# Two transformer feed-forward layers around an attention on 8 cores: rows 4 to 7 of the first layer sorted by expert into 15 blocks through DRAM

### Which function is being tuned?

```python
def _L0_ffn_ref(x, Wg, W1, b1, Wo, bo):          # D = 128, H = 256, E = 8, TOP_K = 2
    gate_scores = softmax(einsum('btd,ed->bte', x, Wg))
    topk_val, topk_idx = top_k(gate_scores, 2)
    topk_val = topk_val / (topk_val.sum(-1, keepdims=True) + 1e-9)
    comb = (one_hot(topk_idx, E) * topk_val[..., None]).sum(-2)
    for e in range(E):
        h = einsum('btd,hd->bth', x, W1[e]) + b1[e]
        a, b = split(h, 2, axis=-1)
        out += (einsum('bth,dh->btd', a * sigmoid(b), Wo) + bo) * comb[..., e:e + 1]
    return out

x = x + 0.5 * ffn(layernorm(x))
x = x + attention(layernorm(x))    # causal, one head of 128, its own layer norm, then Wfc
x = x + 0.5 * ffn(layernorm(x))
```

### Which lines change?

The second layer (rows 8 to 11) and rows 0 to 3 stay as they are, 64 beats. The 32 beats of rows 4 to 7 are replaced. From the choice of experts of these 512 tokens the kernel computes on the chip, by two small groups of matmuls and ten small VectorE operations, a slot number for each of the 1,024 pairs of token and expert, so that the pairs of one expert fill whole blocks of 128. GpSimd scatters the normalised rows to DRAM by 8 indirect transfers, SyncE fetches them back as 15 blocks, TensorE transposes them, and each block is multiplied with one expert, whose place in the weights comes from a register. The products go to DRAM in four stores, and GpSimd gathers two rows for each token by 8 indirect transfers. ScalarE and VectorE then weigh and add these two. In the order of the beats the 15 blocks follow the 32 beats of rows 0 to 3; nearly the whole attention stands between the last block (beat 46) and the first beat of row 8 (beat 47). The weights are loaded once, not twice as wide, and the last column's rows are spread over the partitions by two matmuls for each expert.

```diff
-FIRST = [beat for e in range(E) for beat in [(r, e) for r in range(MACRO)] + FILL.get(e, [])]
-BEATS = FIRST + [(r, e) for r in range(MACRO, ROWS) for e in range(E) if (r, e) not in FIRST]
+SPARSE = [4, 5, 6, 7]
+SORTED = ROWS
+BLOCKS = 2 * len(SPARSE) + E - 1
+TURNED = [(lo, min(lo + 4, BLOCKS)) for lo in range(0, BLOCKS, 4)]
+FETCHES = [(0, 4), (4, 8), (8, BLOCKS)]
+KEEPS = [(0, 4), (4, 8), (8, 12), (12, BLOCKS)]
+BEAT_RUNS = [(0, 0, 1), (1, 0, 2), (0, 1, 2), (2, 0, 3), (0, 2, 4), (1, 2, 4), (0, 4, 5), (2, 3, 4), (3, 0, 3),
+             (1, 4, 5), (0, 5, 6), (3, 3, 4), (2, 4, 6), (3, 4, 6), (1, 5, 6), (0, 6, 7), (2, 6, 7), (3, 6, 7),
+             (1, 6, 7), (3, 7, 8), (0, 7, 8), (2, 7, 8), (1, 7, 8), (12, 0, 15), (8, 0, 3), (9, 0, 2), (10, 0, 4),
+             (9, 2, 4), (10, 4, 6), (8, 3, 4), (9, 4, 5), (10, 6, 7), (9, 5, 7), (11, 0, 1), (9, 7, 8), (10, 7, 8),
+             (8, 4, 5), (11, 1, 2), (8, 5, 6), (11, 2, 5), (8, 6, 8), (11, 5, 8)]
+BEATS = [(r, e) for r, lo, hi in BEAT_RUNS for e in range(lo, hi)]
...
 PE_STAGES = {
+    29: "sT 0",
+    31: "sT 1, sT 2, sT 3",
+    46: "gT 0, gT 1, gT 2, dn 0, dn 1, gT 3, dn 2, M, dn 3, aT 0, qv 0, aT 1, sc 0 0, qv 1, bw, sc 1 0, gT 4, gT 5, dn 4, dn 5, pT 0 0, pT 1 0, pv 0 0, gT 6, pv 1 0, aT 2, dn 6, gT 7, qv 2, dn 7, sc 2 0, aT 3, sc 2 1, qv 3, sc 3 0, aT 4, pT 2 0, yT 0, sc 3 1, pT 2 1, pv 2 0, pv 2 1, fc 0, qv 4, yT 1, pT 3 0, fc 1, pT 3 1, pv 3 0, yT 2, xT 3, pv 3 1, fc 2, xT 4",
...
 POOL_STAGES = {
+    0: "wl 2, scatter 1 3, scatter 0 3, wl 4, scatter 1 1, scatter 1 2",
+    1: "scatter 1 0, scatter 0 0, sub 7, scatter 0 2, scatter 0 1, wl 6",
+    2: "tile_sums 3 2, tile_sums 3 4, tile_sums 1 2, tile_sums 2 2, tile_sums 2 4, tile_sums 0 2",
+    3: "tile_sums 2 6, tile_sums 1 4, tile_sums 0 4, tile_sums 3 6, tile_sums 0 6, tile_sums 1 6",
+    4: "g_total 0, g_total 1, a_rs 0, a_rs 1, gather 1 1, gather 0 0",
+    5: "gather 1 0, gather 0 1, gather 1 2, gather 0 2, gather 0 3, gather 1 3",
...
@@ sync
-                sp.dma_start(w1_raw[:, e, :, :], w1_in[:, e, :, :]).then_inc(w1_done[e], 16)
+                sp.dma_start(w1_raw[:, e, :], w1_in[:, e, :]).then_inc(w1_done[e], 16)
...
+            sp.dma_start(x_slots.rearrange("(b p) d -> p b d", p=P), warm[:, None, 0:D].to_broadcast([P, BLOCKS, D])).then_inc(slots_clear, 16)
             sp.dma_start(params[:, :], params_in).then_inc(params_done, 16)
+            sp.wait_ge(sub_pool, len(SUB_POOL))
+            sp.wait_ge(scattered, 16 * 2 * len(SPARSE))
+            for n, (lo, hi) in enumerate(FETCHES):
+                sp.dma_start(x_sorted[:, lo:hi, :], x_slots[lo * P:hi * P, :].rearrange("(b p) d -> p b d", p=P)).then_inc(fetched[n], 16)
+            for n, (lo, hi) in enumerate(KEEPS):
+                sp.wait_ge(gated_done, beat_of(SORTED, hi - 1) + 1)
+                sp.dma_start(g_slots[lo * P:hi * P, :].rearrange("(b p) h -> p b h", p=P), g_sorted[:, lo:hi, :]).then_inc(kept[n], 16)
@@ gpsimd
+            def scatter(c, n):
+                wait.wait_ge(slots_clear, 16)
+                wait.wait_ge(slots_known, 1)
+                pool.indirect_dma_start(x_slots, bass.IndirectOffsetOnAxis(goes_to[:, c, n:n + 1], 0), xn[:, SPARSE[n], :], None)\
+                    .then_inc(scattered, 16)
+
+            def gather(c, n):
+                for done in kept:
+                    wait.wait_ge(done, 16)
+                pool.indirect_dma_start(g_two[:, n, c, :], None, g_slots, bass.IndirectOffsetOnAxis(goes_to[:, c, n:n + 1], 0))\
+                    .then_inc(gathered[n], 16)
@@ tensor
+            def sorted_experts(b):
+                n = BEATS[b][1]
+                to = h_bank[b % RING][:, :]
...
+                held = expert_at.pop(n)
+                at = bass.ds(pe.snap(held, donate=True, min_val=0, max_val=(E - 1) * H2), H2)
+                high_w, low_w = (w[:, :, :].rearrange("p e h -> p (e h)")[:, at] for w in (w1_h, w1_l))
+                ins = pe.matmul(to, sorted_part(xT_h, sT_h, n, n + 1)[:, 0, :], high_w, start=True, stop=False)
...
+                pe.matmul(to, sorted_part(xT_h, sT_h, n, n + 1)[:, 0, :], low_w, start=False, stop=False)
+                pe.matmul(to, sorted_part(xT_l, sT_l, n, n + 1)[:, 0, :], high_w, start=False, stop=True).then_inc(h_done, 1)
@@ scalar and vector
+            def first_part(n):
+                wait.wait_ge(comb_known, 1)
+                wait._wait_ge(act.activation(g_two[:, n, 0, :], g_two[:, n, 0, :], ACT.Copy, scale=comb_two[:, 0, n:n + 1]),
+                              gathered[n], 32).then_inc(first_done, 1)
...
+                if r in SPARSE:
+                    n = SPARSE.index(r)
+                    ins = dve.scalar_tensor_tensor(out=sum_of(r), in0=g_two[:, n, 1, :], scalar=comb_two[:, 1, n:n + 1],
+                                                   in1=g_two[:, n, 0, :], op0=ALU.mult, op1=ALU.add)
```

More of the change, by code:

```diff
@@ L22 @@
 U32 = mybir.dt.uint32
+I32 = mybir.dt.int32
 ALU = mybir.AluOpType
@@ L38 @@
 LN_EPS, TOPK_EPS, MASKED = 1e-05, 1e-09, -1e30
+SLOT_TILE = [0, 2, 4, 6]
+SLOT_KEYS = [2, 4, 6, 8]
+SLOT_ROW = [8, 9, 10, 11]
+SLOTS = len(SLOT_TILE)
+SHARED = 0
+ROWS = 12
+ROW_TILE = [0, 1, 2, 3, 4, 5, 6, 7, 0, 2, 4, 6]
 WG_AT = P
@@ L67 @@
 LAST_DVE = 2
[L68 to L71, removed]
+SUB_POOL = [1, 3, 5, 7]
+SUB_DVE = [e for e in range(E) if e not in SUB_POOL]
+LOW_POOL = [2, 4, 6]
 LOW_DVE = [e for e in range(E) if e not in LOW_POOL]
@@ L80, in tile_of, with nth_row, first_of, before @@
 def tile_of(r):
-    return r if r < TILES else 2 * (r - TILES)
+    return ROW_TILE[r]
+def nth_row(r):
+    return ORDER.index(r)
+def first_of(parts, n):
+    return next(k for k, (lo, hi) in enumerate(parts) if lo <= n < hi)
+def before(r, n):
+    return ORDER[nth_row(r) - n]
 def group_of(t):
@@ L102, in group_of_row @@
     return next(g for g, (lo, hi) in enumerate(FFN_GROUPS) if lo <= r < hi)
+TILES_OF = [[0, 1, 2, 3, 4, 5, 6, 7], [1, 0, 3, 2, 5, 4, 7, 6]]
+QV_ORDER = [(kind, t) for t in range(TILES) for kind in ("qv" if t in SLOT_TILE else "v")]
 def q_at(j):
-    return 3 * j
+    return QV_ORDER.index(("q", SLOT_TILE[j]))
 def v_at(t):
-    return t + t // 2 + 1
+    return QV_ORDER.index(("v", t))
 def qv_parts(a):
     lo, hi = KEY_GROUPS[a]
-    own = sum(t % 2 == 0 for t in range(lo, hi))
-    return hi - lo + own, v_at(lo) - (lo % 2 == 0)
@@ L123 @@
-FIRST_WEIGHED = [next(((r, e) for r, e in BEATS if lo <= r < hi and e >= RAW_E[r]), None) for lo, hi in FFN_GROUPS]
+    at = [n for n, (_, t) in enumerate(QV_ORDER) if lo <= t < hi]
+    return len(at), at[0]
 PE_STAGES = {
[L140 to L175, removed]
+    -1: "bc 3, bc 1, warm 1, bc 0, bc 4, warm 5, bc 2, warm 2, warm 0, xT 2, bc 5, xT 0, warm 3, lg 2, bc 6, lg 0, warm 4, xT 1, rank",
@@ L176 @@
+    52: "yT 3",
+    54: "fc 3",
+    60: "xT 6",
+    62: "lg 6",
+    78: "gT 9, warm_end 1, gT 10, gT 8, dn 9, dn 8, gT 11, dn 10, dn 11, warm_end 0, warm_end 2",
 }
 ACT_STAGES = {
[L179 to L213, removed]
@@ new lines @@
+    0: "wh 2",
+    2: "wh 4, sig 2, sig 0",
+    3: "sig 1",
+    4: "bc 7",
+    9: "wh 5",
+    11: "wh 6, raw 1 0",
+    14: "raw 1 2, raw 1 1, raw 2 3",
+    17: "wh 7",
+    18: "raw 2 2",
+    19: "raw 2 1",
+    21: "raw 0 0",
+    22: "raw 1 3",
+    24: "raw 0 3",
+    27: "raw 0 5, raw 1 5, sT 0",
+    29: "raw 0 2, raw 2 0",
+    30: "sT 2",
+    31: "raw 0 1, sT 1",
+    34: "raw 0 4, sT 3, raw 1 4",
+    46: "gT 0, gT 1, gT 2, gT 3, scaled, M, aT 0, qv 0, aT 1, consts, exp 0 0, qv 1, part 0, part 1, gT 4, gT 5, exp 1 0, pT 0 0, part 2, pT 1 0, gT 6, part 3, aT 2, gT 7, qv 2, aT 3, qv 3, exp 2 0, exp 2 1, aT 4, pT 2 0, yT 0, pT 2 1, exp 3 0, exp 3 1, yT 1, pT 3 0, pT 3 1, qv 4, xT 3, yT 2, xT 4",
@@ L230 @@
+    49: "xT 5, sig 4, sig 3",
+    51: "yT 3",
+    52: "sig 5",
+    56: "raw 10 2",
+    57: "raw 10 1, raw 10 3",
+    58: "raw 10 0",
+    60: "xT 6, raw 9 2",
+    61: "raw 9 1, raw 9 0, raw 9 3",
+    65: "bo 10",
+    66: "bo 8, raw 8 3",
+    67: "sig 6",
+    68: "raw 8 0",
+    69: "raw 8 1",
+    70: "raw 8 2",
+    72: "raw 8 5, raw 8 4",
+    74: "raw 11 0",
+    75: "raw 11 1, raw 8 6, raw 8 7",
+    78: "gT 9, gT 10, gT 8, bo 11, bo 9, gT 11",
 }
 DVE_STAGES = {
[63 rows of a table removed]
+    -1: "order, f_stat 0, lastl, wg_sub, f_stat 1, f_mean 0, f_mean 1, wl 1, f_norm 0, f_stat 2, f_mean 2, sub 0, sub 4, f_norm 2, sub 2, wl 0, wgl, xT 2, f_norm 1, xT 0, lg 2, top 2, below 2, places 2, choose 2, xT 1, rk0, lg 0, rk1, rk2, rk3, rk4, top 0, rk5, rk6, rk7",
@@ new lines @@
+    0: "rk8, lg 1",
+    1: "rk9, top 1, below 0, below 1, places 0",
+    2: "places 1",
+    3: "wl 3, w0 0",
+    6: "w0 1, w1 0, choose 0",
+    7: "w1 1, w2 0, choose 1, w3 0, w2 1, w3 1, bk0, w4 0, w4 1",
+    8: "sub 6",
+    9: "w5 0, w5 1, w6 0",
+    11: "wl 5, w6 1",
+    18: "bk1, resid 1",
+    20: "wl 7",
+    21: "w0 2",
+    22: "bk2",
+    27: "sT 0",
+    31: "sT 1",
+    33: "resid 3, sT 2",
+    34: "sT 3",
+    35: "g_total 2",
```

(155 more changed lines are left out.)

423 lines of the change are left out of this document (254 added, 169 removed), and 90 rows, old and new, of tables (BANK_USES, DVE_STAGES, POOL_STAGES).

### Where does the old version spend its time?

One profiled execution on the slowest core, in us unless ns is written; L12 is line 12 of the kernel. 1 busy time (PEld: TensorE's weight loads), 2 busy tenths in 40 slices (PEclk: granted clock), 3 DMA queues, 4 the chain that ended last, 5 costly groups with the idle time before them and its releaser, 6 DMA issues.

```text
span 125.1 us, 2022 instructions; the slowest of 8 cores (121.1 to 125.1 us)
## 1 busy us (share of the span) xinstructions
PE 112.0 (89%) x542; PEld 85.9 (69%) x542; DVE 98.9 (79%) x373; ACT 82.5 (66%) x223; POOL 77.6 (62%) x101
## 2 busy tenths in 40 slices
PE   4985587998199999999999989999999999999955
PEld 2553345776097888778988768778957888777643
DVE  0373899999963878999769979896975798899981
ACT  4032745789392486355799795579769988977660
POOL 3208695873729808996969645595440269896970
PEclk9999999999975699999999999999999999999999
DMA  3999996000000000000000000000000000000002
GB/s 73 232 238 298 330 321 247 4 0 5 3 0 0 0 0 0 0 3 0 8 0 0 0 0 0 0 5 0 0 3 0 3 5 0 0 0 0 0 0 84
DMA packets 2314, 5.83 MB, mean 47 GB/s; under 512 B 256, under 2 KB 1024, under 8 KB 2304
## 3 DMA queue, kind: packets, MB, share of 16 engines
q1 hardware_dynamic: 2304, 5.71, 15.7%
HBM read 5.45 MB, written 0.26 MB: 46 GB/s over the span
## 4 chain that ended last, share of the span: by engine, by line
PE 66%; DVE 18%; DMA 9%; ACT 2%; issue 2%; SPq 2%; ACTq 0%; DVEq 0%
PE h L880 16%; PE h L885 14%; PE h L884 14%; DMA ident_x<-x 9%; PE bank_U L854 3%; DVE gated L1078 3%; DVE xn L957 3%; DVE gated L1062 2%; DVE comb L1050 2%; PE bank_S L784 2%; DVE gated L1067 2%; SPq L525 1%; PE bank_T L784 1%; PE bank_G L831 1%; PE bank_U L831 1%
## 5 line engine op out<-in xcount | busy, mean ns | idle before, releaser
L880 PE MATMUL h<-w_h,xT_h 128*128 128x512 f32 x96 | 42.7, 444 | 7.1 <-DVE gated L1067 2.6
L724 ACT ACTIVATE gate<-h 128x256 f32<-128x256 f32 x96 | 35.0, 384 | 16.1 <-PE h L885 15.8
L591 POOL TENSOR_TENSOR gated<-gated 128x512 f32<-128x512 f32 x27 | 35.0, 1303 | 12.5 <-ACT gated L699 7.0
L885 PE MATMUL h<-w_h,xT_l 128*128 128x512 f32 x96 | 38.9, 405 | 0.0
L884 PE MATMUL h<-w_l,xT_h 128*128 128x512 f32 x96 | 38.8, 405 | 0.0
L1067 DVE SCALAR_TENSOR_TENSOR gated<-h,comb,gate 128x256 f32<-128x256 f32 x56 | 25.2, 474 | 5.0 <-ACT gate L724 4.8
L880 PEld LDWEIGHTS h<-w_h,xT_h 128*128 128x128 f32 x96 | 18.9, 197 | 14.5 <-DVE gated L1067 4.7
L885 PEld LDWEIGHTS h<-w_h,xT_l 128*128 128x128 f32 x96 | 18.6, 194 | 4.5
L884 PEld LDWEIGHTS h<-w_l,xT_h 128*128 128x128 f32 x96 | 18.7, 195 | 2.4
L699 ACT ACTIVATE gated<-gated,comb 128x256 f32<-128x256 f32 x34 | 16.0, 506 | 2.5 <-DVE comb_sum L1053 2.5
L1062 DVE TENSOR_TENSOR gated<-h,gate 128x256 f32<-128x256 f32 x40 | 15.5, 412 | 0.6 <-ACT gate L724 0.5
(11 more groups left out here) (217 smaller groups left out, 202.6 us busy)
## 6 DMA issues: line engine op xcount, KB each, us to landing
w_raw<-w SPq DMA_DIRECT2D x8, 512.0 KB, 10.8
params_rows<-params SPq DMA_DIRECT2D x1, 641.0 KB, 14.5
ident_x<-x SPq DMA_DIRECT2D x1, 256.0 KB, 13.4
out<-ident_x SPq DMA_DIRECT2D x4, 64.0 KB, 1.6
ident_x<-x SPq DMA_DIRECT2D x1, 200.0 KB, 2.7
ident_x<-x SPq DMA_DIRECT2D x1, 128.0 KB, 10.7
```

What stands on the lines that cost most here:

```text
L591: ins = pool.tensor_tensor(g[:, 0:2, :], g[:, 0:2, :], g[:, e:e + 2, :], ALU.add)
L724: wait._wait_ge(act.activation(gate[:, b % RING, :], h_bank[b % RING][:, H:2 * H], ACT.Sigmoid), h_done, b + 1).then_inc(gate_done, 1)
L880: ins = pe.matmul(to, xT_h[:, r, :], w1_h[:, e, :], start=True, stop=False)
L885: pe.matmul(to, xT_l[:, r, :], w1_h[:, e, :], start=False, stop=True).then_inc(h_done, 1)
```

### What were the times without the change?

| what | value |
|---|---|
| median of 3 runs | 126.69 us (125.68 to 128.15) |
| the profiled execution's own time | 126.69 us |
| span in its trace | 125.1 us on the slowest core, 121.1 to 125.1 us over the eight |
| PE busy | 112.0 us (89% of the span) |
| DVE busy | 98.9 us (79%) |
| ACT busy | 82.5 us (66%) |
| POOL busy | 77.6 us (62%) |
| chain that ended last | PE 66%, DVE 18%, DMA 9% of the span |
| moved by DMA | 5.83 MB, nearly all in the first 22 us |

### Faster or slower?

The kernel now needs 6.5% more time.

The changed kernel takes 135.49 us (median of 12 runs, 134.13 to 138.62) and the kernel before, beside it, 127.47 us (median of 12 runs). The ratio is 1.065, with a 95% interval of 1.058 to 1.073: slower, by some 8 us. Its profiled execution took 137.40 us and has a span of 135.8 us on the slowest core.

The account below looks back on a forecast made before the run. It took TensorE to bound the kernel wherever beats run. First beats end at 38 us, blocks 51, gathers 65, row 8 starts 79, last beat 104, end 114; the clock adds about 2. Predicted 115.5 us, range 106 to 128.

Parts of the forecast that it names:

- A beat costs 0.77 us, so 17 beats save 13 us: TensorE: a beat costs about 0.77 us at full clock, so taking away 17 of 96 beats saves 13 us.
- The low rates of 6 and 5 beats in 10 us: TensorE, 80 to 100 us of the kernel before: only 6 and 5 beats ran, as late tiles' attention shares the engine.
- Half the bytes of weights, so the 32 first beats are done by 38 us, not 46: Start: weight loads, landing 10.8 us after issue, limit it; halved from 512 KB, they let 32 beats finish by about 38 us.
- Fifteen blocks in 11 us: TensorE after the fetch and transposes: block 0 comes at 40 us and the fifteen blocks end at 51 us.
- 1 to 1.6 us for each indirect transfer: GpSimd: 8 scatters and 8 gathers, one behind the other, 1 to 1.6 us each, judged from a 64 KB store.
- The way back holds up tile 7 and so row 8: After the blocks: last store lands at 54 us, gathers at 65; then tile 7's attention, so row 8 starts near 79.
- Some 13 us with TensorE nearly idle: Tile 7 after the gathers: down projection, norm, keys, scores, softmax and values take some 13 us, TensorE nearly idle.
- Row 8's beats and the end take 35 us: From row 8 near 79 us: its 32 beats take 25 us to 104, and the end follows 10 us later, at 114.
- The way to the other side: Indirect transfers over 2.5 us each, both groups on the path, add 20 us or more: 134 us; slower by over 2%: 0.13.
- the 2 us that had been added for the clock: Whole kernel: the clock falling after idle stretches, as at 35 to 40 us (0.58 granted), adds about 2 us.

### Why was the prediction wrong?

The prediction was 115.5 us, 76% for a gain; the changed kernel takes 135.49 us, 6.5% more than the one before.

**The main cause.** The 17 beats (one row times one expert, three matmuls) that the change takes away cost next to nothing where they stood, and the change makes the attention start 18 us later. The beats lay over an attention chain (from the first finish, which is the addition that completes row 0 of the first layer, over norms, keys, scores, softmax, values and projection to the norm of row 8) that takes 32.3 us with them. With 16 such beats left out of the kernel before, the chain took 31.2 us and the kernel 0.991 (0.983 to 0.998) of its time; in the traces TensorE's part of the chain that ended last fell from 27.6 to 8.1 us, and VectorE and ScalarE, with 14.3 and 7.8 us, set the pace in its place. In the changed kernel the chain starts at 69.2 us and not at 51.0: 18.2 us later. It is 1.9 us longer, and 9.4 us come back behind row 8, whose beats now share TensorE with less attention. That is the 10.7 us between the two spans. Of the 18.2 us, 7.1 come before the last of the first 32 beats: the ranks, the small matmuls from which the slot numbers follow, stand ahead of the first one. The other 11.1 come behind it, where GpSimd sums rows 0 to 3 until 68.0 us and TensorE has the 15 blocks until 67.5.

Point by point:

1. **"A beat costs 0.77 us, so 17 beats save 13 us": wrong.** This was the reason given for a gain, though the sum that led to 115.5 us does not contain it. The rate was read from a stretch where mostly beats ran (13 in 10 us). From 51 to 83 us of the kernel before, PE is busy for 31.95 of 32.3 us, which looks like a bound; but with 16 beats less it is busy for 23.86 us of 31.2 and the stretch stays. A second path through VectorE and ScalarE was nearly as long. The low rates of 6 and 5 beats in 10 us between 80 and 100 us, which the prediction quoted, were a sign that beats and attention run mixed there: of 63 and 57 matmuls only 18 and 15 are of beats.

2. **"Half the bytes of weights, so the 32 first beats are done by 38 us, not 46": wrong by 16 us, and the term of the sum that missed most.** They were done at 54.0 us. The weights did land sooner, 7.2 us after issue and not 10.8. But TensorE works its list in order, and the change puts the transposes and the router of tiles 4 to 7 and the ranks ahead of beat 0. Tiles 4 to 7 landed at 12.2 us, the ranks' matmuls ran at 23.9, and the first beat at 25.8, not 9.4. From 20 to 25 us the granted clock was 0.50, the lower of its two levels (1.2 GHz), after an idle stretch from 12.9 to 16.1 us. The diff shows this order; the prediction did not follow it. Putting four beats ahead of the ranks did not help (139.9 us), since on the median core the ranks then came 4.4 us later and the last of the 32 beats 3.8 us later. All 32 beats early was not tried.

3. **"Fifteen blocks in 11 us": about right.** They took 13.5 us with their transposes, from 54.0 to 67.5 us. The scatters, thought to run from about 21 to 35 us, ran from 30.7 to 44.0, and the blocks waited for the beats ahead of them.

4. **"1 to 1.6 us for each indirect transfer": right.** GpSimd issued the gathers 1.25 us apart, and the scatters with some of its other work between; each instruction took 0.94 to 1.37 us. The eight gathers, from 73.4 to 83.3 us:

```profile
73.43 1.09 POOL L657 DMA_INDIRECT last_rows<-g_slots,goes_to  x1 [0.21 <-issue]
74.83 0.97 POOL L657 DMA_INDIRECT last_rows<-g_slots,goes_to  x1 [0.30 <-issue]
...
82.35 0.95 POOL L657 DMA_INDIRECT last_rows<-g_slots,goes_to  x1 [0.30 <-issue]
```

5. **"The way back holds up tile 7 and so row 8": true only for a little.** While the gathers ran, the attention of the first tiles went on: the first finish had come at 69.2 us, and the first exponentials came at 78.2. With stores and gathers left out the kernel took 133.4 us (1.054), and with the way out gone too 131.7 us (1.037): both trips are worth some 3.6 us. That is also what refutes DRAM as the cause; without any of it the kernel still loses to the one before.

6. **"Some 13 us with TensorE nearly idle" from the last gather to row 8: too small, and TensorE wasn't idle.** It took 20.1 us, from 83.3 to 103.4, and PE was busy for 17.5 of them, at a mean clock of 0.92. In all, the attention that no beat covers takes 34.2 us from the first finish to row 8, at a mean clock of 0.85. In the kernel before, moving the same stages behind the last beat of row 7, with no other change, costs 22 us (149.2 us, ratio 1.179). That shows that such a move is dear and is not its price here, since that kernel has 39.7 us between the last beat of row 7 and row 8.

7. **"Row 8's beats and the end take 35 us": about right**, 32.4 us. The prediction took 115.0 us for the last beat of the kernel before; it began at 116.5.

8. **The way to the other side** was named as indirect transfers of over 2.5 us each. The time ended on that side at 1.25 us each, so that the outcome was foreseen there for a reason that did not occur.

The parts account for the miss: 16 us late at the end of the 32 beats, 2 back because the blocks followed them at once, 2.5 more for the blocks, 1.8 more from there to the last gather, 6 more to row 8, 2.6 less behind it, and the 2 us that had been added for the clock lie within these parts. That makes 20 us, from 116 to the trace's 135.8.

What stays open: how the 5 us split by which the changed kernel without its trips (131.7 us) is above the kernel with 16 beats out (126.9 us, attention still covered). Ranks, the order of the first beats, the fewer GpSimd sums and the uncovered attention all lie in it, and they do not add: with 16 beats out, moving the attention behind row 7 costs 16.5 us, with all beats 22. Open as well is whether GpSimd's sums or the 15 blocks count for the first finish, and what the lower clock costs.

### What carries over to other kernels?

Before a saving is priced at the busy rate of the engine, ask whether another path of nearly the same length stands beside the work taken away. Leave the work out of the kernel before, with the order kept, and time that; here one run (0.991) told that there was next to nothing to win. Where streams are in order, follow what a change puts ahead of the first item of each list, and what it puts between the last item of one phase and the first of the next. Also ask when the last input of the next phase is complete: here row 0's last beat moved from 29.5 to 51.5 us. Whether sorting by expert pays with other beats left for the attention to run under was not tried.
